# Gate values in spare columns of a PSUM bank, and the quantisation grid on the vector engine in the last steps

## The chip, the cores and the metric

One core of a Trainium2 chip runs the kernel: TensorE (PE), VectorE (DVE), ScalarE (ACT), GpSimd (POOL) and SyncE (SP, which issues the transfers). The metric is the device time of one execution in microseconds, as the median of several runs. The inputs are 16 batches of 100 tokens with 256 features, and for each batch 361 context rows with 256 features.

## The reference

Two layers of cross-attention, each with a feed-forward part. Cut to what matters here:

```python
x = x + xattn0(layernorm(x), ctx)      # 16 heads, q.k/4, top-32 of 361 keys, softmax over these, @ Wo.T + bo
# feed-forward 0, on xf = layernorm(x) as 100 tokens a batch
scores = sigmoid(xf @ gate_w.T)                       # (tokens, 8)
_, sel = top_k(scores + expert_bias, 2)
top_scores = take_along_axis(scores, sel)
routed_in = (xf[token_ids] * scores_sorted[:, None])  # bf16, 2 experts a token
h = square(relu(routed_in @ w_up[e].T)); routed_out = h @ w_down[e].T
x = x + sum over the 2 experts + square(relu(xf @ shared_w_up.T)) @ shared_w_down.T
x = x + xattn1(layernorm(x), ctx)      # rope on q and k, softmax over all 361 keys, @ W_o.T
# feed-forward 1: blocks of 32 columns, scale = max|.| / 7.5
xq = nearest value on the FP6 (e2m3) grid of layernorm(x) / scale
x = x + (xq * scale) @ wd.T + bias     # wd: the weight, quantised in the same way
```

## The kernel before

**One program, five streams.** Nothing is scheduled by a compiler: for each engine a function `step` writes that engine's instructions in their final order, with semaphores where one engine needs another's result. `run_steps` calls it for the steps −1 to 18. A step has 28 ticks (k) and takes up to five batches at once, each in another stage (`st.batch(lag)`):

- `prep`, batch s+1: layer norm, query, key and value projections.
- `att0`, batch s: attention of layer 0, in 13 tiles of up to 128 rows (16 heads × 100 tokens). PE writes the scores, DVE finds the top 32 in four rounds of MAX8 and MATCH_REPLACE (L1145, L1166), ACT and POOL make the weights from what is left, PE transposes them and multiplies by V.
- `mid`, batch s−1: output projection of layer 0, layer norm, gates, the experts and the shared part, and the keys of layer 1.
- `att1`, batch s−2: attention of layer 1. For each tile DVE takes the negated maximum (nb<-S, L1075), ACT the exponential (E, L954), PE transposes E into a bank (TB), ACT reads that out (PT, L784), and PE multiplies by V into bank C1 (`second_weighted`, L572).
- `tail`, batch s−3: output projection of layer 1, and the quantised feed-forward part.

In steps 3 to 14 all five stages run. Step 15 is the last with `att0` (and top-k). Step 16 has mid 15, att1 14 and tail 13; step 17 has att1 15 and tail 14; step 18 has only tail 15.

**The gates.** PE computes the eight gate logits of 100 tokens into a PSUM bank at tick 9. ACT makes `gexp` = exp(−logit) at tick 10 (L857). Then DVE's `gating(st, q)`, whose seven pieces q = 45 to 51 stand one by one between the MAX8 and MATCH_REPLACE of ticks 11 and 12: `gsc` = gexp + 1 (L1103), its reciprocal (L1106), `gbias` = gsc + expert bias (L1109), the eight values sorted, `gtop` (L1112), a copy of the two largest to `gkeys` (L1115), their marks in `gmark` (L1118), and `gates` = gsc where it is marked, else 0 (L1123). The last sets `gates_ready`, for which ACT (XE, L891) and POOL (XE, L1289) wait at tick 13: each scales the tokens by four experts' gates. All of gexp, gsc, gbias, gtop, gkeys, gmark and gates are SBUF tiles of 100 partitions. Beside this, POOL does the rope multiply of the keys at tick 11 (KS, L1283).

**Bank C1.** It holds 512 columns. `second_weighted` writes columns 0 to 399, a quarter of the heads after the other (`quads_of(t)`); ACT copies these at tick 4 of the step after a batch's last tile, and `turn_back` (L518) writes the transposed result over columns 0 to 511 of rows 0 to 99. DVE normalises that into CX1 (`normalise`, at h = 13 of `side`, L992) and sets `cx1_ready`. Before the next batch's first quarter is written, PE waits for this.

**The quantised rows.** `side(st, h)` is DVE's list of small work, two entries (h) a tick. For the tail it finds block maxima and scales (h = 25 to 27), the power of two of each value (h = 32, L1024) and its maximum with 1 (h = 34, L1028), which sets `binade_ready`. Ten operations of `on_grid` (L338) then round to the grid, the last of them multiplying by the scale and setting `xd_ready`; PE transposes the result (PB<-ident,QW, L528). POOL does the ten at ticks 18, 19, 20 and 22 (`GRID`) in all steps with `att1`, that is up to step 17; in step 18 DVE does them in one piece at h = 36.

Of the kernel before, what the change touches and what calls it, by code (L numbers as in the profile page):

```python
# [7 lines left out]
ALU = mybir.AluOpType  # L8
# [77 lines left out]
def wait(eng, sem, value):  # L86

    if value > 0:
        eng.wait_ge(sem, value)
# [32 lines left out]
def attention_ffn_kernel(nc, a, out):  # L122
    with ExitStack() as ctx:
        def sb(name, shape, dt=F32):
            return ctx.enter_context(nc.sbuf_tensor(name, shape, dt))
# [56 lines left out]
        X2 = [sb(f"X2_{q}", [TOK, DM]) for q in (0, 1)]  # L182
        X3 = sb("X3", [TOK, DM])
        X4 = [sb(f"X4_{q}", [TOK, DM]) for q in (0, 1)]
        gexp = sb("gexp", [TOK, NE])
        gsc = sb("gsc", [TOK, NE])
        gbias = sb("gbias", [TOK, 2 * NE])
        gtop = sb("gtop", [TOK, 8])
        gkeys = sb("gkeys", [TOK, 8])
        gmark = sb("gmark", [TOK, 2 * NE])  # L190
        gates = sb("gates", [TOK, NE])
# [12 lines left out]
        def pb(name):  # L204
            return ctx.enter_context(nc.psum_tensor(name, [P, 512], F32))
# [2 lines left out]
        S1 = pb("S1")  # L208
        TB = pb("TB")
        C0, C1 = pb("C0"), pb("C1")  # L210
        PA, PB = pb("PA"), pb("PB")


# [242 lines left out]
        def _(pe):  # L456
# [115 lines left out]
            def second_weighted(st, b, t):  # L572
                if b:
                    if 0 in quads_of(t):
                        wait(pe, cx1_ready, b.n(1))
                    if t == 0:
                        if not st.batch(1):
                            A.wait_read(pe, Step(st.off - 1), "v1_0")
                            B.wait_read(pe, Step(st.off - 1), "v1_2")
                    T.wait_read(pe, Step(b.off + 2 + (2 * t + SECOND + 2) // TICKS), ("pt1", t))  # L580
                    weighted(b, t, C1, PT1, V1, c1_full, quads_of(t), [range(q * PER_Q, (q + 1) * PER_Q) for q in range(NQ)])
# [198 lines left out]
        def _(act):  # L780
# [49 lines left out]
            def work(st, k):  # L830
# [14 lines left out]
                if mid:  # L845
                    if k == 5:
                        read_tokens(A, PA, st, "cx0T", CXT0, bv0)
                    if k == 6:
                        read_values(A, PA, st, "v1_1", V1[mid.par], 1)
                    if k == 7:  # L850
                        read_values(A, PA, st, "v1_0", V1[mid.par], 0)
                    if k == 9:
                        read_tokens(A, PA, st, "xn1T", XNT[1])
                    if k == 10:
                        wait(act, gates_ready, mid.n(1))
                        B.wait_full(act, st, "gate")
                        nc.scalar.activation(gexp[:, :], PB[0:TOK, 0:NE], ACT.Exp, scale=-1.0).then_inc(B.free, 1)  # L857
                        wait(act, hs_ready, mid.n(1))
                        read(A, st, "sh_up", [(HS[:, :, :], hidden(0), None)], ACT.Relu)
                if tail and k == 4:  # L860
# [101 lines left out]
        def _(dve):  # L962
            chain = [0]

            def link(ins):
                chain[0] += 1
                ins.then_inc(dve_chain, 1)
                return chain[0]
# [26 lines left out]
            def side(st, h):  # L995

                prep, att0, mid, att1, tail = (st.batch(x) for x in (-1, 0, 1, 2, 3))
                if tail:
                    if h == 12:
                        reciprocals(tail, C1, rec1, c1_turned, "r1")  # L1000
                    if h == 13:
                        normalise(C1, CX1, rec1, cx1_ready, "r1")
                    if h == 17:
                        B.wait_full(dve, st, "out1")
                        nc.vector.tensor_tensor(X3[:, :], PB[0:TOK, 0:DM], X2[tail.par][:, :], ALU.add).then_inc(B.free, 1)
                    if h == 18:
                        B.wait_read(dve, st, "out1")
                        layer_stats(X3[:, :], 3)
                    if h == 19:
                        layer_mv(3)  # L1010
                    if h == 25:
                        dve.wait_ge(xn_ready[3], tail.n(1, 1))
                        marks["q"] = link(nc.vector.tensor_reduce(qs[0:TOK, 0, 0:NB], XN[3][:, :].rearrange("p (b k) -> p b k", k=BLK),
                                                                  AX.X, ALU.max, apply_absolute_value=True))
                    if h == 26:
                        linked(marks["q"])
                        marks["q"] = link(nc.vector.tensor_scalar(qs[0:TOK, 1, 0:NB], qs[0:TOK, 0, 0:NB], 1.0 / FP6_MAX, 1e-30, ALU.mult, ALU.max))
                    if h == 27:
                        linked(marks["q"])
                        nc.vector.reciprocal(qs[0:TOK, 2, 0:NB], qs[0:TOK, 1, 0:NB]).then_inc(scale_ready, 1)  # L1020
                    if h == 32:

                        dve.wait_ge(y_ready, tail.n(1, 1))
                        marks["q"] = link(nc.vector.tensor_scalar(QW[1][:, :].bitcast(I32), QW[0][:, :].bitcast(I32),  # L1024
                                                                  0x7F800000, None, ALU.bitwise_and))
                    if h == 34:
                        linked(marks["q"])
                        nc.vector.tensor_scalar(QW[1][:, :], QW[1][:, :], 1.0, None, ALU.max).then_inc(binade_ready, 1)  # L1028
                    if h == 36 and not att1:

                        dve.wait_ge(binade_ready, tail.n(1, 1))
                        on_grid(nc.vector, link, linked, marks, QW, TOK, DM, xd_ready, range(10))
                    if h == 54:
                        B.wait_full(dve, st, "ff")
                        dve.wait_ge(x3b_ready, tail.n(1, 1))
                        dve.wait_ge(stored, tail.n(16, 16))
                        nc.vector.tensor_tensor(X4[tail.par][:, :], PB[0:TOK, 0:DM], X3[:, :], ALU.add).then_inc(B.free, 1)
                    if h == 55:
                        B.wait_read(dve, st, "ff")
                        dve.sem_inc(x4_ready, 1)  # L1040
# [54 lines left out]
            def gating(st, q):  # L1095

                mid = st.batch(1)
                if not mid:
                    return
                if q == 45:  # L1100

                    B.wait_read(dve, st, "gate")
                    marks["g"] = link(nc.vector.tensor_scalar(gsc[:, :], gexp[:, :], 1.0, None, ALU.add))  # L1103
                if q == 46:
                    linked(marks["g"])
                    marks["g"] = link(nc.vector.reciprocal(gsc[:, :], gsc[:, :]))  # L1106
                if q == 47:
                    linked(marks["g"])
                    marks["g"] = link(nc.vector.tensor_tensor(gbias[:, 0:NE], gsc[:, :], ebias[:, :], ALU.add))  # L1109
                if q == 48:  # L1110
                    linked(marks["g"])
                    marks["g"] = link(nc.vector.max(out=gtop[:, :], in_=gbias[:, 0:NE]))  # L1112
                if q == 49:
                    linked(marks["g"])
                    marks["g"] = link(nc.vector.tensor_copy(gkeys[:, 0:2], gtop[:, 0:2]))  # L1115
                if q == 50:
                    linked(marks["g"])
                    marks["g"] = link(nc.vector.match_replace(out=gmark[:, :], in_to_replace=gkeys[:, :], in_values=gbias[:, :], imm_value=PICKED))  # L1118
                if q == 51:

                    linked(marks["g"])
                    wait(dve, xe1_ready, mid.n(1))
                    nc.vector.scalar_tensor_tensor(gates[:, :], gmark[:, 0:NE], 0.5 * PICKED, gsc[:, :], ALU.is_ge, ALU.mult).then_inc(gates_ready, 1)  # L1123

            def step(st):

# [66 lines left out]
        def _(gp):  # L1193
# [57 lines left out]
            def step(st):  # L1251
                prep, att0, mid, att1, tail = (st.batch(x) for x in (-1, 0, 1, 2, 3))
                for k in range(TICKS):
# [58 lines left out]
                    if tail:  # L1312
                        if k == 10:
                            layer_norm(tail, X3[:, :], 3)
                        if k == 14:
                            gp.wait_ge(scale_ready, tail.n(1, 1))
                            scaled(QW[0], TOK, DM, XN[3][:, :], y_ready)
                        if k == 15:

                            gp.wait_ge(xn_ready[3], tail.n(1, 1))  # L1320
                            nc.gpsimd.tensor_tensor(X3[:, :], X3[:, :], bff[:, :], ALU.add).then_inc(x3b_ready, 1)
                        if k == 18 and att1:
                            gp.wait_ge(binade_ready, tail.n(1, 1))
                            settle()
                        if k in GRID and att1:
                            on_grid(nc.gpsimd, link, linked, marks, QW, TOK, DM, xd_ready, GRID[k])
                    if prep:
                        if k == 9:
# [95 lines left out]
```

## Time and profile before

| what | value |
|---|---|
| median of 3 runs | 1158.69 us (1155.79 to 1161.35) |
| the profiled execution: its own time, its span | 1158.25 us, 1156.5 us |
| PE busy | 969.7 us, 84% of the span |
| DVE busy | 1014.6 us, 88%, 3185 instructions |
| ACT busy | 756.7 us, 65% |
| POOL busy | 744.8 us, 64%, 1126 instructions |
| weight loads (PEld) busy | 655.5 us, 57% |
| chain that ended last | PE 48%, DVE 21%, ACT 14%, issue 10%, POOL 6% |

Busy shares are means over the whole span. The chain follows the last instruction back to what released it, step by step, and tells on which engines the time lies. In the page's 40 slices DVE is at 90% or more from the fourth to the thirty-sixth, and PE mostly over 80%; the first slices hold the start, in which weights are loaded and quantised, and the last four the steps 16 to 18, where DVE falls to 20 to 40%.

### The profile page before, as it was taken

How to read it: one execution, taken by the hardware profiler on the slowest of the kernel's cores; microseconds unless marked ns; L12 is line 12 of the kernel's file. 1: busy time of each engine (PE TensorE's matmuls, PEld its weight loads, DVE VectorE, ACT ScalarE, POOL GpSimd, SP SyncE). 2: the span in 40 equal slices, each digit the busy share in tenths (PEclk: the TensorE clock that was granted, in tenths of full speed). 3: DMA queues.
4: the chain of work that ended last, by engine and by line, in shares of the span. 5: the costliest groups of instructions: out<-in, count | busy, mean ns of one | idle time of the engine just before them, and what ended most of it. 6: DMA issues, size and time to landing. Idle time of an engine off the chain costs nothing.

```text
span 1156.5 us, 26040 instructions
## 1 busy us (share of the span) xinstructions
PE 969.7 (84%) x8388; PEld 655.5 (57%) x8388; DVE 1014.6 (88%) x3185; ACT 756.7 (65%) x1690; POOL 744.8 (64%) x1126
## 2 busy tenths in 40 slices
PE   4667788888888988889898988889888988878873
PEld 2435565665656666665655666565656666555542
DVE  3889999999999999999999999999999999994323
ACT  2646577676867767686867667686867767575631
POOL 2636564675777776675777767676776767665551
PEclk8569899999999999999999999999999999999976
DMA  6410000001010100101010000101010000000000
GB/s 212 138 39 30 22 26 9 27 14 38 15 34 17 35 6 15 35 14 38 14 34 18 28 12 14 37 14 38 15 35 17 27 12 14 22 14 21 4 5 7
DMA packets 25984, 33.84 MB, mean 29 GB/s; under 512 B 3538, under 2 KB 23290, under 8 KB 25850
## 3 DMA queue, kind: packets, MB, share of 16 engines
q1 hardware_dynamic: 25850, 32.18, 9.1%
q8 instruction: 69, 1.13, 0.4%
q14 instruction: 65, 0.53, 0.2%
HBM read 22.98 MB, written 1.64 MB: 21 GB/s over the span
## 4 chain that ended last, share of the span: by engine, by line
PE 48%; DVE 21%; ACT 14%; issue 10%; POOL 6%; DMA 0%; SPq 0%; DVEq 0%; ACTq 0%; POOLq 0%; another core or an unknown queue 0%
PE PA L458 11%; PE PB L458 10%; DVE V L1145 8%; PE S L458 8%; PE TB L505 8%; DVE R L1166 7%; PE S0a L458 3%; PE C L458 3%; PE S0b L458 2%; ACT XE L891 2%; ACT ER L815 2%; ACT E L929 2%; ACT PT L784 2%; DVE gkeys L1115 2%; POOL WT L1249 1%
## 5 line engine op out<-in xcount | busy, mean ns | idle before, releaser
L1166 DVE MATCH_REPLACE8 R<-V,R 128x361 f32<-128x361 f32 (+1 forms) x624 | 318.3, 515 | 0.0
L1145 DVE MAX8 V<-R 128x8 f32<-128x361 f32 (+1 forms) x624 | 299.8, 517 | 3.0
L1249 POOL TENSOR_TENSOR WT<-E,ER 128x361 f32<-128x361 f32 (+1 forms) x208 | 198.3, 958 | 107.4 <-ACT ER L815 106.7
L784 ACT ACTIVATE PT<-TB 128x384 f32<-128x384 f32 (+1 forms) x416 | 198.6, 477 | 96.4 <-PE TB L505 95.3
L458 PE MATMUL S<-K,QB 128*128 128x361 f32 (+1 forms) x424 | 166.9, 482 | 3.6 <-POOL QB L1223 3.6
L1075 DVE TENSOR_REDUCE nb<-S 128x1 f32<-128x361 f32 (+1 forms) x196 | 101.3, 517 | 57.9 <-PE S L458 57.8
L505 PE MATMUL TB<-ident_sb,WT 128*128 128x128 f32 (+1 forms) x624 | 106.9, 282 | 25.5 <-POOL WT L1249 24.5
L505 PE MATMUL TB<-ident_sb,E 128*128 128x128 f32 (+1 forms) x624 | 106.6, 280 | 24.6 <-ACT E L954 17.2
L815 ACT ACTIVATE ER<-R,nb 128x361 f32<-128x361 f32 (+1 forms) x208 | 122.7, 593 | 2.0 <-DVE R L1166 2.0
L954 ACT ACTIVATE E<-S,nb 128x361 f32<-128x361 f32 (+1 forms) x196 | 109.9, 561 | 16.1 <-DVE nb L1075 14.6
L1263 POOL TENSOR_SCALAR nb<-V 128x1 f32<-128x1 f32 (+1 forms) x208 | 38.5, 192 | 110.6 <-DVE V L1145 89.0
L458 PE MATMUL S0a<-K,QB 64*128 64x361 f32 (+1 forms) x216 | 98.6, 538 | 10.4 <-ACT E L929 9.8
L505 PEld LDWEIGHTS TB<-ident_sb,WT 128*128 128x128 f32 (+1 forms) x624 | 73.9, 146 | 56.3 <-issue 29.9
L505 PEld LDWEIGHTS TB<-ident_sb,E 128*128 128x128 f32 (+1 forms) x624 | 68.8, 143 | 62.8 <-issue 28.2
L458 PE MATMUL C<-PT,V 128*17 128x100 f32 (+1 forms) x3072 | 90.4, 254 | 4.9 <-ACT PT L784 4.9
L458 PE MATMUL S0b<-K,QB 64*128 64x361 f32 x192 | 88.2, 541 | 6.7 <-ACT E L929 6.6
L1212 POOL TENSOR_SCALAR rstd<-mv 100x1 f32<-100x1 f32 x64 | 15.1, 237 | 114.6 <-DVE mv L984 112.0
L458 PEld LDWEIGHTS C<-PT,V 128*17 128x17 f32 (+1 forms) x3072 | 63.0, 98 | 30.7 <-issue 20.9
L458 PE MATMUL PA<-ctxT,wk_sb 128*128 128x361 f32 x192 | 73.0, 505 | 4.7 <-ACT QR L784 3.5
L1145 DVE MAX8 V<-S0a 128x8 f32<-128x361 f32 (+1 forms) x104 | 54.6, 525 | 20.1 <-PE S0b L458 20.1
L458 PEld LDWEIGHTS S<-K,QB 128*128 128x128 f32 (+1 forms) x424 | 65.8, 192 | 11.2 <-issue 4.1
L458 PE MATMUL PA<-XET,w_up_sb 128*128 128x100 bf16 x768 | 48.2, 208 | 27.6 <-ACT HR L784 16.5
(170 smaller groups left out, 2189.3 us busy)
## 6 DMA issues: line engine op xcount, KB each, us to landing
ctxT<-in_ctxT SPq DMA_DIRECT2D x32, 361.0 KB, 3.1
KS<-KP SPq DMA_DIRECT2D x32, 180.5 KB, 2.2
PT<-in_w_up SPq DMA_DIRECT2D x4, 704.0 KB, 5.9
PT<-in_w_down SPq DMA_DIRECT2D x8, 256.0 KB, 3.8
Xin<-in_x SPq DMA_DIRECT2D x16, 100.0 KB
QR<-QR SPq DMA_DIRECT2D x32, 50.0 KB, 1.8
out<-X SPq DMA_DIRECT2D x16, 100.0 KB
PT<-in_w_down SPq DMA_DIRECT2D x8, 96.0 KB, 3.9
```

The costliest lines, as they stand in the source:

```text
L458: return nc.tensor.matmul(o, l, r, start=start, stop=stop)
L505: last = nc.tensor.transpose(TB[:, c * P:c * P + n], src[0:n, c * P:(c + 1) * P], ident[0:n, 0:n])
L784: last = nc.scalar.activation(dst, src, func if bias is None else ACT.Identity, **({} if bias is None else {"bias": bias}))
L815: nc.scalar.activation(ER[alt(b, t)][0:n, :], r_of(t)[0:n, :], ACT.Exp, bias=nb0_of(t)).then_inc(er_ready, 1)
L891: last = nc.scalar.activation(XE[:, e, :], XN[1][:, :], ACT.Copy, scale=gates[:, e:e + 1])
L929: nc.scalar.activation(E[ebuf(b, t)][0:n, :], S0[q][0:n, 0:KEYS], ACT.Exp, bias=nb0_of(t)).then_inc(e0_ready, 1)
L954: nc.scalar.activation(E1[q][0:n, 0:KEYS], s1_bank(b, t)[0:n, 0:KEYS], ACT.Exp, bias=nb1[0:n, t:t + 1]).then_inc(e1_ready, 1)
L1075: nc.vector.tensor_reduce(nb1[0:n, t:t + 1], s1_bank(b1, t)[0:n, 0:KEYS], AX.X, ALU.max, negate=True).then_inc(nb1_ready, 1)
L1145: ins = nc.vector.max(out=V8[0:n, q, r, :], in_=src)
L1166: ins = nc.vector.match_replace(out=r_of(t)[0:n, :], in_to_replace=V8[0:n, q, r, :], in_values=src, imm_value=GONE)
L1249: nc.gpsimd.tensor_tensor(WT[q][0:n, 0:KEYS], E[ebuf(b, t)][0:n, :], ER[q][0:n, :], ALU.subtract).then_inc(w0_ready, 1)
L1263: nc.gpsimd.tensor_scalar(nb0_of(t), V8[0:n, q, 0, 0:1], -1.0, 1.0, ALU.mult, ALU.mult).then_inc(nb0_ready, 1)
```

## The change

Three things change.

1. `gexp`, `gsc` and `gtop` are no SBUF tiles any more but slices of eight columns of bank C1, at columns 400, 408 and 416 of rows 0 to 99. `gbias`, `gkeys`, `gmark` and `gates` stay in SBUF.
2. Two waits guard these columns. ACT waits for the tail's `cx1_ready` ahead of the gates' exponential. PE waits for this step's `gates_ready` ahead of the tile of `second_weighted` that writes the first quarter (tile 3, tick 13, or tick 14 for the last two batches).
3. The grid runs on POOL only in steps with `att0`. In steps 16, 17 and 18 it runs on DVE, two operations at each of h = 36 to 40.

```diff
@@ sb tiles
-        gexp = sb("gexp", [TOK, NE])
-        gsc = sb("gsc", [TOK, NE])
-        gtop = sb("gtop", [TOK, 8])
@@ PSUM banks
         C0, C1 = pb("C0"), pb("C1")
+        G0 = NH * TOK // PER_Q
+        gexp, gsc, gtop = (C1[0:TOK, G0 + n * NE:G0 + (n + 1) * NE] for n in range(3))
@@ PE, second_weighted
                     if 0 in quads_of(t):
                         wait(pe, cx1_ready, b.n(1))
+                        if st.batch(1):
+                            pe.wait_ge(gates_ready, st.batch(1).n(1, 1))
@@ ACT, work
                         wait(act, gates_ready, mid.n(1))
+                        if tail:
+                            act.wait_ge(cx1_ready, tail.n(1, 1))
                         B.wait_full(act, st, "gate")
-                        nc.scalar.activation(gexp[:, :], PB[0:TOK, 0:NE], ACT.Exp, scale=-1.0).then_inc(B.free, 1)
+                        nc.scalar.activation(gexp, PB[0:TOK, 0:NE], ACT.Exp, scale=-1.0).then_inc(B.free, 1)
@@ DVE, side
-                    if h == 36 and not att1:
-                        dve.wait_ge(binade_ready, tail.n(1, 1))
-                        on_grid(nc.vector, link, linked, marks, QW, TOK, DM, xd_ready, range(10))
+                    if 36 <= h < 41 and not att0:
+                        if h == 36:
+                            dve.wait_ge(binade_ready, tail.n(1, 1))
+                        on_grid(nc.vector, link, linked, marks, QW, TOK, DM, xd_ready, range(2 * (h - 36), 2 * (h - 35)))
@@ DVE, gating (and five more lines of this kind)
-                    marks["g"] = link(nc.vector.tensor_tensor(gbias[:, 0:NE], gsc[:, :], ebias[:, :], ALU.add))
+                    marks["g"] = link(nc.vector.tensor_tensor(gbias[:, 0:NE], gsc, ebias[:, :], ALU.add))
...
@@ POOL, step
-                        if k == 18 and att1:
+                        if k == 18 and att0:
                             gp.wait_ge(binade_ready, tail.n(1, 1))
                             settle()
-                        if k in GRID and att1:
+                        if k in GRID and att0:
                             on_grid(nc.gpsimd, link, linked, marks, QW, TOK, DM, xd_ready, GRID[k])
```

The other lines of the diff write `gexp`, `gsc` and `gtop` without `[:, :]` in the same way. The instructions of PE and ACT keep their order. DVE has 20 more, POOL 20 fewer.

DVE around the gates in a regular step, before; `C` is the bank C1, `S0a` and `S0b` are score banks:

```order
L1103 TENSOR_SCALAR gsc<-gexp 100x8
L1166 MATCH_REPLACE R<-V,R 128x361
L1106 RECIPROCAL gsc<-gsc 100x8
L1166 MATCH_REPLACE R<-V,R 128x361
L1109 TENSOR_TENSOR gbias<-gsc,ebias_sb 100x8
L1075 TENSOR_REDUCE nb<-S 128x1
L1145 MAX V<-S0a 128x8
L1112 MAX gtop<-gbias 100x8
L1145 MAX V<-S0b 128x8
L1115 COPY gkeys<-gtop 100x2
```

The same place of the change:

```order
L1107 TENSOR_SCALAR C<-C 100x8
L1170 MATCH_REPLACE R<-V,R 128x361
L1110 RECIPROCAL C<-C 100x8
L1170 MATCH_REPLACE R<-V,R 128x361
L1113 TENSOR_TENSOR gbias<-C,ebias_sb 100x8
L1079 TENSOR_REDUCE nb<-S 128x1
L1149 MAX V<-S0a 128x8
L1116 MAX C<-gbias 100x8
L1149 MAX V<-S0b 128x8
L1119 COPY gkeys<-C 100x2
```

Every instruction stands where it stood; only what the gate operations read and write is another.

DVE in step 17 before, with the score maxima of layer 1 (nb) of the last batch between the pieces of the tail's quantisation (QW):

```order
L1075 TENSOR_REDUCE nb<-S0a 128x1
L1024 TENSOR_SCALAR QW<-QW 100x256
L1028 TENSOR_SCALAR QW<-QW 100x256
L1075 TENSOR_REDUCE nb<-S 128x1
L1075 TENSOR_REDUCE nb<-S0a 128x1
```

The same place of the change:

```order
L1031 TENSOR_SCALAR QW<-QW 100x256
L1079 TENSOR_REDUCE nb<-S 128x1
L346 TENSOR_SCALAR QW<-QW 100x256
L348 TENSOR_TENSOR QW<-QW 100x256
L350 TENSOR_TENSOR QW<-QW 100x256
L352 TENSOR_TENSOR QW<-QW 100x256
L354 TENSOR_SCALAR QW<-QW 100x256
L356 TENSOR_TENSOR QW<-QW 100x256
L358 TENSOR_SCALAR QW<-QW 100x256
L360 TENSOR_TENSOR QW<-QW 100x256
L1079 TENSOR_REDUCE nb<-S0a 128x1
L362 TENSOR_TENSOR QW<-QW 100x256
```

Eight of the ten grid operations now stand between the maximum of tile 6 and that of tile 7, and the other two behind the latter.

## Rows read from the trace of the kernel before

**Rows 1.** Windows: length, busy of PE, PEld, DVE, ACT, POOL, PEclk, DMA, GB/s.

```profile
68.00:130.00 62.00, 48.67 (x376) 30.52 (x374) 61.49 (x199) 37.72 (x84) 32.68 (x53) 0.88 0.05 15
557.83:622.89 65.06, 57.67 (x526) 39.65 (x525) 62.42 (x200) 46.23 (x106) 46.03 (x70) 1.00 0.08 23
622.89:689.75 66.86, 59.65 (x526) 40.90 (x525) 62.78 (x200) 46.60 (x106) 46.03 (x70) 0.97 0.08 23
```

**Rows 2.** Views of two lines: count, ns min/median/max, first and last start.

```profile
L1115 DVE COPY gkeys<-gtop x16: 143/1626/1673, 106.0 to 1069.5; 100x2 f32<-100x2 f32 x16
...
L992 DVE TENSOR_TENSOR CX<-C,rec x32: 395/405/425, 90.7 to 1136.4; 100x256 f32<-100x256 f32 x32
```

**Rows 3.** Timeline of step 8: start, duration, engine, line, operation [idle before <-releaser].

```profile
555.00 1.72 POOL L1283 TENSOR_TENSOR KS<-KS,rope_s_sb 128x722 f32<-128x722 f32 x1
...
555.12 1.63 DVE L1115 COPY gkeys<-gtop 100x2 f32<-100x2 f32 x1
```

**Rows 4.** Groups by form, line L1145: busy us, mean ns, idle before.

```profile
L1145 DVE MAX8 V<-R 128x8 f32<-128x361 f32 x576 | 274.5, 516 | 0.0
...
L1145 DVE MAX8 V<-S0a 128x8 f32<-128x361 f32 x96 | 50.4, 525 | 20.1 <-PE S0b L458 20.1
```

**Rows 5.** Timeline of step 8, behind the gates.

```profile
557.83 0.26 DVE L1123 SCALAR_TENSOR_TENSOR gates<-gmark,gsc 100x8 f32<-100x8 f32 x1
...
559.62 0.71 PE L458 MATMUL C<-PT,V 128*17 128x100 f32 x24
...
559.86 1.69 ACT L891 ACTIVATE XE<-XN,gates 100x256 bf16<-100x256 f32 x4
...
564.73 0.49 ACT L784 ACTIVATE PT<-TB 128x384 f32<-128x384 f32 x1
...
564.81 0.52 DVE L1075 TENSOR_REDUCE nb<-S 128x1 f32<-128x361 f32 x1
...
565.36 0.56 ACT L954 ACTIVATE E<-S,nb 128x361 f32<-128x361 f32 x1
...
566.30 0.57 ACT L784 ACTIVATE HR<-PA 128x500 bf16<-128x500 f32 x1
...
567.02 0.61 PE L458 MATMUL PA<-XET,w_up_sb 128*128 128x100 bf16 x10 [1.08 <-ACT HR L784]
...
574.23 0.54 DVE L1075 TENSOR_REDUCE nb<-S 128x1 f32<-128x361 f32 x1 [0.53 <-PE S L458]
```

**Rows 6.** Timeline of step 1, the two gate operations on DVE.

```profile
104.55 0.55 DVE L1109 TENSOR_TENSOR gbias<-gsc,ebias_sb 100x8 f32<-100x8 f32 x1
...
105.98 0.79 DVE L1115 COPY gkeys<-gtop 100x2 f32<-100x2 f32 x1
```

**Rows 7.** Timeline of step 15.

```profile
1011.06 1.29 DVE L1109 TENSOR_TENSOR gbias<-gsc,ebias_sb 100x8 f32<-100x8 f32 x1
...
1013.45 0.55 PE L505 MATMUL TB<-ident_sb,E 128*128 128x128 f32 x3 [1.13 <-ACT E L954]
```

**Rows 8.** Timeline of step 16.

```profile
1071.63 1.71 ACT L891 ACTIVATE XE<-XN,gates 100x256 bf16<-100x256 f32 x4 [0.41 <-DVE gates L1123]
...
1084.52 0.54 DVE L1075 TENSOR_REDUCE nb<-S0a 128x1 f32<-128x361 f32 x1 [3.58 <-PE S0a L458]
```

**Rows 9.** Timeline of step 17, around the grid.

```profile
1119.79 0.53 DVE L1075 TENSOR_REDUCE nb<-S 128x1 f32<-128x361 f32 x1 [1.41 <-PE S L458]
...
1121.78 0.49 ACT L784 ACTIVATE PT<-TB 128x384 f32<-128x384 f32 x1 [0.66 <-PE TB L505]
...
1122.17 0.56 ACT L954 ACTIVATE E<-S0a,nb 128x361 f32<-128x361 f32 x1
...
1126.25 0.39 PE L528 MATMUL PB<-ident_sb,QW 100*128 100x100 f32 x2 [1.13 <-POOL QW L367]
```

**Rows 10.** Timeline of step 18, the first and the eighth grid operation on DVE.

```profile
1146.29 0.29 DVE L347 TENSOR_SCALAR QW<-QW 100x256 f32<-100x256 f32 x1
...
1149.11 0.42 DVE L361 TENSOR_TENSOR QW<-QW 100x256 f32<-100x256 f32 x1
```

More of the change, by code:

```diff
@@ L1102, in gating @@
                     B.wait_read(dve, st, "gate")
-                    marks["g"] = link(nc.vector.tensor_scalar(gsc[:, :], gexp[:, :], 1.0, None, ALU.add))
+                    marks["g"] = link(nc.vector.tensor_scalar(gsc, gexp, 1.0, None, ALU.add))
                 if q == 46:
                     linked(marks["g"])
-                    marks["g"] = link(nc.vector.reciprocal(gsc[:, :], gsc[:, :]))
+                    marks["g"] = link(nc.vector.reciprocal(gsc, gsc))
                 if q == 47:
                     linked(marks["g"])
-                    marks["g"] = link(nc.vector.tensor_tensor(gbias[:, 0:NE], gsc[:, :], ebias[:, :], ALU.add))
+                    marks["g"] = link(nc.vector.tensor_tensor(gbias[:, 0:NE], gsc, ebias[:, :], ALU.add))
                 if q == 48:
                     linked(marks["g"])
-                    marks["g"] = link(nc.vector.max(out=gtop[:, :], in_=gbias[:, 0:NE]))
+                    marks["g"] = link(nc.vector.max(out=gtop, in_=gbias[:, 0:NE]))
                 if q == 49:
@@ L1122, in gating @@
                     wait(dve, xe1_ready, mid.n(1))
-                    nc.vector.scalar_tensor_tensor(gates[:, :], gmark[:, 0:NE], 0.5 * PICKED, gsc[:, :], ALU.is_ge, ALU.mult).then_inc(gates_ready, 1)
+                    nc.vector.scalar_tensor_tensor(gates[:, :], gmark[:, 0:NE], 0.5 * PICKED, gsc, ALU.is_ge, ALU.mult).then_inc(gates_ready, 1)
             def step(st):
```

## The prediction, made before the changed kernel was run

> **What bounds the kernel now.** The page comes first: the vector engine (DVE) is busy for 88% of the span and the tensor engine (PE) for 84%, and the chain that ended last lies on PE for 48% and on DVE for 21%. Two engines with little room share the path, so each change has to be priced in the stage where it stands. The table of windows gives the stages [rows 1]. Step 1 is DVE's: 61.49 us busy of 62.00. A regular step (there are twelve, 3 to 14) takes 65.06 us, in which DVE works 62.42 and PE 57.67. One of the two that take longer takes 66.86 us with nearly the same work and a granted clock of 0.97.
>
> The view of one line shows what the change is about [rows 2]. The copy of two sorted values takes 143 ns at best and 1626 ns in the median. The timeline of step 8 tells why [rows 3]: it starts at 555.12 us and ends at 556.75; GpSimd's (POOL's) multiply of KS runs from 555.00 to 556.72. A DVE operation between small SBUF tiles is held until POOL's ends, and everything behind it in DVE's order waits as well. Operations with one operand in PSUM do not show this: the normalise of the context (CX<-C,rec) takes 395 to 425 ns in all 32 cases, beside busy POOL steps too [rows 2].
>
> **The change, part by part.**
>
> *The held operations.* The copy now reads the PSUM bank, and so does the addition of the expert bias, the other one that was held (0.55 us in step 1, 1.29 in step 15 [rows 6, 7]). Both stand at the same place in DVE's order. I take that they are no longer held, because CX never is [rows 2]. A regular step then saves 1626 − 143 = 1.48 us of DVE time.
>
> *The price of PSUM.* No row shows an eight-column operation on PSUM. The nearest is the search for eight maxima: 525 ns from a bank against 516 from SBUF [rows 4], so 9 ns, and seven operations cost 0.06 us a step. Below, nothing: no row shows PSUM cheaper. I take zero. The Trainium skill, "VectorE: DVE Perf Modes", section "The TRN2 errata — SBUF-src ops pay a fixed extra latency per instruction", gives VectorE 58 cycles ahead of its elements from SBUF and 120 from PSUM at 0.96 GHz; that is an estimate of 65 ns for each operation and 0.45 us a step. The 9 ns of these rows speak against it; by it the sum below would be near −3.4 instead of −4.7 us.
>
> *What a regular step gains.* Most of the 1.48 us goes nowhere. DVE waits 0.53 us for PE's scores at 574.23 as it is [rows 5], and a DVE that arrives there earlier waits longer. The gates have slack as well: they are written from 557.83 to 558.09, and the scaling by them (XE, on the scalar engine, ACT) starts at 559.86 without a wait [rows 5]. One place passes on to PE. ACT reads PT at 564.73 and starts the exponential E only at 565.36, 0.63 us later, just after DVE's maximum nb of 564.81 [rows 5]; where nothing was late the same two are 0.39 us apart (1121.78 and 1122.17 [rows 9]). So 0.24 us comes from the late DVE. Behind E in ACT's order stands HR (566.30), for which PE waits 1.08 us at 567.02 [rows 5]. With nb 1.48 us earlier, the 0.24 us goes, twelve times: −2.9. Bounds: 0, if PE loses it at a later wait for another engine, and 1.48 a step (rival C).
>
> *Step 1.* It is bound by DVE [rows 1], and what DVE saves carries: 0.79 − 0.15 for the copy and 0.55 − 0.15 for the addition [rows 6], −1.0. Bounds 0 and −1.0. Step 2 I count at zero, as the regular ones without the late E; PE sets its pace.
>
> *Step 15.* The addition takes 1.29 us [rows 7] in place of 0.15, and PE waits 1.13 for the exponential that waits for DVE behind it [rows 7]: −1.1. Bounds 0 and −1.1.
>
> *Step 16.* XE waits 0.41 us for the gates [rows 8], and the copy ahead of them is held here as well: −0.4. Bounds 0 and −0.4.
>
> *The two new waits* cost nothing. PE's first multiply into the quarter of C1 that is turned back over the spare columns runs at 559.62, 1.53 us after the gates [rows 5]; as DVE saves time, that slack grows. If the gates were later than this, PE would stall with all its scores behind it, and with them DVE; gates that come earlier exclude that. ACT's wait asks for the normalise of the older batch's context, which in DVE's order stands several places ahead of the operations that read the exponential; were it late, ACT's next evictions would stand behind it. Other removed and added instructions: none on PE, ACT or the DMA queues.
>
> *The grid in step 16* moves from POOL to DVE: ten operations, two at a time, between score maxima. DVE waits 3.58 us for scores at 1084.52 [rows 8], and eight of the ten take 3.24 us (1146.29 to 1149.53 in step 18 [rows 10]). Zero; if the cover fell short, DVE would reach that maximum late by some tenths.
>
> *The grid in step 17.* Here POOL's grid ends a wait of PE's, 1.13 us at 1126.25 [rows 9]: on DVE the last result comes earlier, and this wait goes. But eight operations stand ahead of the maximum of tile 7. DVE is free for them at 1120.32, when nb of 1119.79 ends [rows 9]; 3.24 us later and with 0.53 for the maximum itself it is ready at 1124.1 less the overlap of neighbours, say 1124.0, and E, which started at 1122.17 [rows 9], starts 1.8 us later. PE alternates with these exponentials, so it arrives 1.8 late where it waited 1.13. Net +0.7 us. Bounds: −1.1 (DVE's lateness hidden behind PE's scores) and +1.8 (the 1.13 comes back at the next wait). I take the difference since both lie on the same alternation. Step 18 had the grid on DVE before and is not changed but for two operations at a time; 0.
>
> **Sum:** −1.0 − 2.9 − 1.1 − 0.4 + 0.7 = −4.7 us. The profiled execution took 1158.25 us, so 1153.55; the median of the runs shown is 0.44 above it, 1158.69, which gives **1154.0**.
>
> **The rivals.**
>
> *B: the clock comes back.* Two of the twelve steps take 66.86 instead of 65.06 us, at a mean granted clock of 0.97 [rows 1]: for some microseconds the clock falls to its lower level, 1.2 GHz instead of 2.4. Both falls come soon after PE's wait of 1.08 [rows 5], which shrinks to 0.84. For it: less idle time of PE right ahead of the fall. Against: the other ten steps have the same wait and no fall. If one or both go, 1.8 us each: 1152.2 or 1150.4. 0.27.
>
> *C: DVE is the bound.* DVE's 62.42 us busy of 65.06 [rows 1] speak for it; if all of 1.48 came through in twelve steps, 17.8 us replace 2.9 and the time is 1154.0 − 14.9 = 1139.1. Against: the wait of 0.53 us [rows 5], and others like it after it, in which DVE is the earlier one. 0.07.
>
> *D: slower by the clock.* The other direction of B: PE comes to its waits at other times, and the clock falls in more steps than the two. Each costs 1.8 us [rows 1]; from three more on (5.4 against 4.7) the kernel is slower than before, with four more it is 1161.2. For: two falls in twelve equal steps show that the margin is thin. Against: PE waits less, not more. 0.08.
>
> *E: the copy is held all the same.* The change would not do what it says, since the copy still writes an SBUF tile (gkeys), and the addition writes gbias and reads the bias there. Against: CX writes SBUF and reads one operand there and is never held [rows 2]. Then only step 17's +0.7 stays: 1159.4. 0.06.
>
> *F: the edges don't pay.* Steps 1, 15 and 16 lose what they gain at the next wait for another engine: −2.9 + 0.7, so 1156.5. For: three of four of these terms come from one wait each. 0.10. The page's 65 ns per operation would end near here (an estimate of 1155.3, from "VectorE: DVE Perf Modes").
>
> **How the numbers follow.** My forecast A has 0.42; its own range is 1152 to 1155.5. The range asked for takes B in with one or both falls gone and a small part of C's gain, down to 1148.5, and F and E, up to 1159.5; outside lie C, D and a remainder, under 0.2. A measurement of this kernel can tell about 0.5%, 5.8 us, from no change: faster begins below 1152.9, slower above 1164.5. A is faster by that much in about a third of its cases (0.15), B in nearly all (0.23), C in all (0.07): 0.45. Slower takes D with six or more falls and a step 17 that goes wrong: 0.04. The rest, 0.51, can't be told from no change.
>
> **What would show it.** Right: the copy at about 0.15 us in all sixteen steps and the addition under 0.2; DVE's wait at the place of 574.23 grown by over a microsecond; E 0.39 after PT and PE's wait for HR near 0.84; a regular step of 64.8 us; in step 17 the maximum of tile 7 behind eight grid operations and no PE wait for the quantised rows. Wrong: a regular step under 64 us (C), a copy that is still held (E), other windows with the clock below 1 (B, D), or a step 17 that is shorter than before.

## The result, and the profile after

The changed kernel takes **1146.33 us** (median of 6 runs, 1144.51 to 1149.11) against 1158.86 for the kernel before on the same chip: ratio 0.9891, interval 0.987 to 0.9912. Run again later as e10 it took 1148.56, ratio 0.9914 (0.9891 to 0.9937). It is faster by about 1%; the forecast was 1154.0, with a range from 1148.5 to 1159.5. The measured time lies below that range. The profiled execution of the changed kernel took 1149.11 us with a span of 1146.9, so its trace has 9.6 of the 12.5 us; the other 2.9 us are mostly that this execution was the longest of the six. The first gates come at 105.6 to 110.8 us in the fourteen traces of this study, whichever kernel it is, so single executions differ by some microseconds ahead of the work that was changed.

The page of the changed kernel, its busy times and the chain by engine:

```profile
span 1146.9 us, 26039 instructions
PE 958.1 (84%) x8388; PEld 648.9 (57%) x8388; DVE 1000.3 (87%) x3205; ACT 754.2 (66%) x1690; POOL 730.7 (64%) x1106
PE 54%; DVE 17%; ACT 16%; issue 9%; POOL 3%; DMA 0%; SPq 0%; ACTq 0%; DVEq 0%; another core or an unknown queue 0%; POOLq 0%
```

DVE has 14.3 us less work, although 20 grid operations came to it, and its share of the chain fell from 21 to 17%.

The views of four gate lines of the changed kernel (count, ns min/median/max, first and last start) answer to [rows 2]:

```profile
L1119 DVE COPY gkeys<-C x16: 130/142/159, 107.4 to 1060.5; 100x2 f32<-100x2 f32 x16
L1113 DVE TENSOR_TENSOR gbias<-C,ebias_sb x16: 143/151/167, 106.4 to 1058.5; 100x8 f32<-100x8 f32 x16
L1110 DVE RECIPROCAL C<-C x16: 194/200/216, 105.8 to 1058.3; 100x8 f32<-100x8 f32 x16
L1116 DVE MAX8 C<-gbias x16: 149/159/167, 106.9 to 1060.3; 100x8 f32<-100x8 f32 x16
```

Nothing is held any more: the copy takes 159 ns at most, where its median was 1626, and the addition 167. In all traces together 99 of these copies and additions took over 0.4 us, all with SBUF sources, and each ended 20 to 30 ns behind an operation of POOL's (96 times the multiply of KS). The 256 with a source in PSUM took 167 ns at most, 111 of the 128 copies among them wholly beside the same multiply. A third operation had been held in part, which the forecast did not count: the last one of the gates (`gates`), 256 ns in the median, now takes 152 (394 in e4, which leaves its source gsc in SBUF, and 146 in e5, which does not).

The table of windows of the changed kernel (columns as in [rows 1]), from the gates of step 8 to those of step 9, and of the step in which the clock had fallen before:

```profile
553.39:618.18 64.79, 57.82 (x525) 39.79 (x524) 61.20 (x199) 46.22 (x106) 45.99 (x70) 1.00 0.08 23
618.18:682.96 64.78, 57.81 (x525) 39.79 (x524) 61.23 (x199) 46.18 (x106) 46.00 (x70) 1.00 0.08 23
```

The first is 0.27 us shorter than its counterpart in [rows 1], the second 2.08, and its granted clock is 1.00 in place of 0.97. One window from the gates of step 3 to those of step 16 shows that the clock fell nowhere in it:

```profile
229.25:1060.98 831.73, 736.85 (x6731) 506.10 (x6730) 771.92 (x2494) 589.28 (x1338) 585.33 (x877) 1.00 0.07 23
```

The timeline of step 8 of the changed kernel, where [rows 5] showed the late exponential, and three waits of DVE behind it:

```profile
561.78 0.48 ACT L785 ACTIVATE PT<-TB 128x384 f32<-128x384 f32 x1
...
562.15 0.57 ACT L957 ACTIVATE E<-S,nb 128x361 f32<-128x361 f32 x1
...
563.08 0.59 ACT L785 ACTIVATE HR<-PA 128x500 bf16<-128x500 f32 x1
...
563.82 0.61 PE L457 MATMUL PA<-XET,w_up_sb 128*128 128x100 bf16 x10 [0.82 <-ACT HR L785]
...
560.69 0.53 DVE L1079 TENSOR_REDUCE nb<-S 128x1 f32<-128x361 f32 x1 [0.30 <-PE S L457]
...
566.03 0.53 DVE L1079 TENSOR_REDUCE nb<-S 128x1 f32<-128x361 f32 x1 [0.62 <-PE S L457]
...
571.02 0.53 DVE L1079 TENSOR_REDUCE nb<-S 128x1 f32<-128x361 f32 x1 [0.70 <-PE S L457]
```

E starts 0.37 us after PT (0.63 before), and PE's wait for HR is 0.82 (1.08). DVE now waits for scores at two places where it did not, and longer at the third.

Step 17 of the changed kernel, with the grid's eight operations ahead of the maximum at 1112.61:

```profile
1112.61 0.53 DVE L1079 TENSOR_REDUCE nb<-S0a 128x1 f32<-128x361 f32 x1
...
1113.17 0.56 ACT L957 ACTIVATE E<-S0a,nb 128x361 f32<-128x361 f32 x1 [1.69 <-DVE nb L1079]
...
1113.79 0.55 PE L504 MATMUL TB<-ident_sb,E 128*128 128x128 f32 x3 [1.54 <-ACT E L957]
...
1115.77 0.34 PE L527 MATMUL PB<-ident_sb,QW 100*128 100x100 f32 x2
```

PE's wait for the quantised rows (1.13 us in [rows 9]) is gone, and one of 1.54 us for the late exponential has come.

**Where the 9.6 us of the trace came from.** The gates themselves were late by the hold in the kernel before, so the stretches are measured from PE's first multiply of the gate logits in one step (PB<-gate_sb,XNT) to that in the next. Up to the one of step 1 the changed kernel is 2.2 us later (104.1 us against 101.9; 100.7 to 105.3 in the fourteen traces, so this is scatter). From step 1 to 2: −2.2 (57.04 to 54.85). From 2 to 3: 0.0. Nine of the regular steps: −2.5 together, 0.24 to 0.42 each. The three regular steps that hold a fall of the clock before: −1.9 (step 3), −1.9 (step 9) and −1.8 (from step 14 to 15). From step 15 to 16: −0.8. From there to the transpose of step 16's quantised rows: −1.8. From there to the end: +1.2. Without the scatter at the start the change is worth 11.8 us between these two traces, and 12.3 between e1 and e10, the second traces of the same two kernels.

### The profile page after: what moved, and what is told of

The parts are those of the page before. It is cut to its first block, busy times and chain, and to the rows that moved or that the text cites. A ratio compares the mean times of both kernels' runs of the same rounds, so it can differ in the third digit from the quotient of the medians.

```text
span 1146.9 us, 26039 instructions
## 1 busy us (share of the span) xinstructions
PE 958.1 (84%) x8388; PEld 648.9 (57%) x8388; DVE 1000.3 (87%) x3205; ACT 754.2 (66%) x1690; POOL 730.7 (64%) x1106
## 3 DMA queue, kind: packets, MB, share of 16 engines
q8 instruction: 69, 1.13, 0.4%
## 4 chain that ended last, share of the span: by engine, by line
PE 54%; DVE 17%; ACT 16%; issue 9%; POOL 3%; DMA 0%; SPq 0%; ACTq 0%; DVEq 0%; another core or an unknown queue 0%; POOLq 0%
PE PA L457 14%; PE PB L457 11%; PE TB L504 9%; PE S L457 8%; DVE V L1149 7%; DVE R L1170 6%; PE S0a L457 4%; PE C L457 3%; PE S0b L457 3%; ACT PT L785 3%; ACT E L932 2%; ACT E L957 2%; ACT XE L894 2%; ACT ER L816 2%; PE PA L527 2%
## 5 line engine op out<-in xcount | busy, mean ns | idle before, releaser
L457 PE MATMUL S<-K,QB 128*128 128x361 f32 (+1 forms) x424 | 163.5, 474 | 3.6 <-POOL QB L1227 3.6
L457 PE MATMUL S0a<-K,QB 64*128 64x361 f32 (+1 forms) x216 | 96.1, 526 | 10.8 <-ACT E L932 10.1
L457 PE MATMUL S0b<-K,QB 64*128 64x361 f32 x192 | 85.9, 528 | 6.7 <-ACT E L932 6.7
```

The lines of the kernel that those rows point to most:

```text
L457: return nc.tensor.matmul(o, l, r, start=start, stop=stop)
```

## The experiments

Two theories stood against each other from the first two traces on. **W**: the copy's hold made DVE late, PE waited longer for it, and the clock fell behind such waits; freed of the hold, PE waits less and keeps its clock. **Z**: the falls of the clock are an accident of one execution. Others (G, P, C) are named in the expectations; C is that of the prediction.

### e1: the kernel before, once more

No edit.

> The kernel before, unchanged, for a second trace. In the first one the granted clock fell to its lower level in steps 3, 9, 14 and 16 (at 240, 632, 994 and 1076 us), 1.7 us of clock lost each time, right behind a PE wait of 1.0 to 1.8 us. Theory W (the waits of PE in this order cause the falls): falls again in several of the steps 3 to 16, three or more, and a ratio of 1.00. Theory Z (the falls are an accident of one execution and explain nothing of the result): none or one, at other places, with the same time of about 1158.

Measured: 1159.4 us, ratio 1.0003 (0.9987 to 1.0019). The table of windows of e1 around four falls, and its timeline ahead of them:

```profile
241.50:245.00 3.50, 3.50 (x17) 2.54 (x16) 2.35 (x8) 3.05 (x7) 1.33 (x3) 0.51 0.03 7
634.00:637.50 3.50, 3.50 (x11) 2.25 (x9) 2.36 (x8) 2.92 (x7) 1.79 (x2) 0.51 0.00 0
995.50:999.50 4.00, 3.92 (x15) 2.53 (x16) 3.79 (x14) 1.52 (x4) 1.87 (x2) 0.57 0.00 0
1077.50:1081.50 4.00, 3.67 (x26) 2.50 (x23) 0.00 (x0) 1.90 (x3) 3.51 (x6) 0.57 0.01 4
```

```profile
241.37 0.50 PE L458 MATMUL PA<-XET,w_up_sb 128*128 128x100 bf16 x5 [1.06 <-ACT HR L784]
...
633.44 0.34 PE L458 MATMUL PA<-XET,w_up_sb 128*128 128x100 bf16 x4 [1.06 <-ACT HR L784]
...
995.58 0.39 PE L528 MATMUL PA<-ident_sb,CX 100*128 100x100 f32 x2 [1.83 <-DVE CX L992]
...
1075.05 0.55 PE L505 MATMUL TB<-ident_sb,E 128*128 128x128 f32 x3 [1.02 <-ACT E L954]
1076.99 0.61 PE L458 MATMUL PA<-XET,w_up_sb 128*128 128x100 bf16 x10 [1.04 <-ACT XET L784]
```

The falls stand in the same four places of the program as in the first trace, each some 3.4 us long and each right behind a PE wait of a microsecond or more. At half the clock for 3.4 us, 1.7 us of clock are lost. Z is out: the falls belong to the kernel before. (The third is at tick 5 of step 15; the expectation calls it step 14, after the gates ahead of it.)

### e2: the PSUM part alone; e3: the grid part alone

e2 is the changed kernel with the grid's conditions of before, e3 the kernel before with those of the change:

```diff
e2, from the changed kernel (and the same for k == 18):
-                    if 36 <= h < 41 and not att0:
+                    if h == 36 and not att1:
...
-                        if k in GRID and att0:
+                        if k in GRID and att1:
```

> The gate values in PSUM, the grid on POOL as before (DVE in step 18 only). Theory W and the hold: the regular steps of the changed kernel (64.8 us, copy 0.14 us), no fall of the clock in steps 3 to 16, and step 17 without the 0.85 us that the changed kernel lost behind step 16: about 1145.5, ratio 0.988 to 0.989. Rival G (the grid on DVE is what gains, in steps 16 and 17): no faster than 1155, ratio above 0.996.

> The grid on DVE in steps 16 and 17, the gate values in SBUF. Hold: the copy lasts 1.6 us as before, regular steps of 65.06 with falls of the clock, and step 17 longer by 0.7 to 0.9: about 1159.6, ratio 1.0007. Rival G: clearly faster, ratio under 0.995.

Measured: e2 1147.08, ratio 0.9906 (0.9886 to 0.9925), no fall between 141 us and 1088, regular steps of 64.77 to 64.96. e3 1158.48, ratio 1.0015 (0.9996 to 1.0034); steps of 65.06 as before, 66.72 for the one with a fall, and falls at 695, 1009, 1019 and 1074 us. The gain is the PSUM part's, and G is out. The grid part moves the places of the falls a little, and in the medians its cost can't be told from nothing. In the traces DVE adds the product of step 17's quantised rows (X<-PB,X) 57.46 us after the last gates in the changed kernel and 56.70 in e2: 0.76 later.

### e4: only the sorted values in PSUM; e5: only the exponential and reciprocals

```diff
e4, from e2:
-        gexp, gsc, gtop = (C1[0:TOK, G0 + n * NE:G0 + (n + 1) * NE] for n in range(3))
+        gtop = C1[0:TOK, G0:G0 + NE]
+        gexp = sb("gexp", [TOK, NE])[:, :]
+        gsc = sb("gsc", [TOK, NE])[:, :]
e5, from e2:
-        gexp, gsc, gtop = (C1[0:TOK, G0 + n * NE:G0 + (n + 1) * NE] for n in range(3))
+        gexp, gsc = (C1[0:TOK, G0 + n * NE:G0 + (n + 1) * NE] for n in range(2))
+        gtop = sb("gtop", [TOK, 8])[:, :]
```

> Of the three PSUM tiles only the sorted values, so that the copy reads PSUM; exponential and reciprocals in SBUF, the grid as before. Hold on the copy alone in steps 3 to 14: the regular steps as with all three, 64.8 us; the bias addition is held in steps 1, 2 and 15 (0.55, 1.6, 1.3 us), so steps 1 and 15 lose 0.4 and 1.1 us of the gain: about 1147, ratio 0.990. Rival P (all seven operations gain from PSUM, not the copy alone): regular steps stay above 65.0 and the ratio above 0.995.

> The counterpart of e4: exponential and reciprocals in PSUM, the sorted values in SBUF again, so that the copy reads SBUF; grid as before. Hold: the copy lasts about 1.6 us again in steps 3 to 14, the bias addition never more than 0.2; regular steps of 65.06 and falls of the clock in some of them, step 15 keeps its 1.1 us: about 1157, ratio 0.998 to 1.000. Rival P: regular steps of 64.8, ratio under 0.993.

Measured: e4 1149.11, ratio 0.992 (0.9902 to 0.9939); e5 1155.98, ratio 0.9979 (0.9964 to 0.9995). The two gate lines in e4 and, below, in e5:

```profile
L1120 DVE COPY gkeys<-C x16: 134/142/159, 105.4 to 1059.3; 100x2 f32<-100x2 f32 x16
L1114 DVE TENSOR_TENSOR gbias<-gsc,ebias_sb x16: 144/149/1597, 103.9 to 1057.5; 100x8 f32<-100x8 f32 x16
```

```profile
L1119 DVE COPY gkeys<-gtop x16: 140/1610/1666, 107.3 to 1068.6; 100x2 f32<-100x2 f32 x16
L1113 DVE TENSOR_TENSOR gbias<-C,ebias_sb x16: 143/148/166, 106.3 to 1066.6; 100x8 f32<-100x8 f32 x16
```

Each operation is free where its source lies in PSUM. With its source in SBUF the copy is held in the median, and the addition in some steps. With the copy free (e4) the regular steps are 64.78 us, with the copy held (e5) 65.06 with two falls, at 242 and 764 us. P is out; the copy alone carries most of the gain. In the interval to the gates of step 15, e4 has 64.43 us where e2 has 63.68: the held addition is worth 0.75 there. e4's trace has a fall of the clock as well, at 1066 us in step 16, where its copy is free.

### e6 and e7: the lost time put back as other work

Behind the copy, in steps 3 to 14 of e2, DVE gets maxima over a scratch tile, two of 300 columns in e6 and three of 455 in e7. By how much later DVE's next operation starts than in e2, this work takes 0.74 us and 1.60 us, a little more than the 0.67 and 1.48 that were meant:

```diff
                 if q == 49:
...
+                    if 3 <= st.off <= 14:
+                        for n in range(3):
+                            nc.vector.tensor_reduce(late_o[:, n:n + 1], late[:, :], AX.X, ALU.max)
```

> e2 with 0.67 us of other work on DVE (two maxima over 300 columns of a scratch tile) behind the copy in steps 3 to 14. Hold and late E: 0.67 is less than the 1.24 us by which the maximum ahead of E now comes early, so the regular step stays at 64.8, no fall comes back, 1146 to 1147. Rival C (DVE is the bound): each of 12 steps is 0.67 longer, 8 us, 1155.

> e2 with 1.48 us of other work on DVE (three maxima over 455 columns) behind the copy in steps 3 to 14: what the hold took, put back without a hold. Theory W: E late by 0.24 again, regular step 65.06, PE's wait for HR 1.07, falls of the clock back in about two of the steps 3 to 13: 1152 to 1154. Rival (the falls went for another reason than DVE's lateness in these steps): 65.06 but no fall, about 1150.

Measured: e6 1145.77, ratio 0.9889 (0.9862 to 0.9917); e7 1152.21, ratio 0.9951 (0.9925 to 0.9976). The timelines of e6 (first line) and of e7, and e7's windows before and in its fall:

```profile
550.20 0.83 DVE L1123 TENSOR_REDUCE late_o<-late 128x1 f32<-128x300 f32 x2
```

```profile
549.86 1.68 DVE L1123 TENSOR_REDUCE late_o<-late 128x1 f32<-128x455 f32 x3
...
756.94 0.25 PE L459 MATMUL PA<-XET,w_up_sb 128*128 128x100 bf16 x2 [1.06 <-ACT HR L787]
```

```profile
750.00:757.00 7.00, 4.97 (x57) 3.17 (x49) 7.00 (x25) 6.01 (x14) 4.94 (x10) 1.00 0.18 53
757.50:761.00 3.50, 3.50 (x11) 2.25 (x9) 2.33 (x8) 2.94 (x7) 1.77 (x2) 0.51 0.03 7
```

e6's work costs nothing: regular steps of 64.78, no fall. So DVE is not the bound there, and C is out. e7's brings back the step of 65.04, the wait for HR of 1.06 and two falls, at 757 behind that wait and at 1068 in step 16. In the regular steps it is DVE's lateness that does it, with the gate values in PSUM all the while; by what DVE is late does not matter. The fall in step 16 is another matter, since nothing was added there.

### e8 and e12: PE's waits filled in the kernel before

PE multiplies an identity matrix into columns that nobody reads, ahead of a wait.

```diff
 def expert_up(st, u):
...
+                if u == 1:
+                    for n in range(5):
+                        mm(C1[:, 424:512], ident[:, :], ident[:, 0:88])
                 A.wait_free(pe, st, f"up{u}")
e12, beside that, at tick 5:
+                        if st.off == 15:
+                            B.wait_read(pe, st, "k1b")
+                            for n in range(8):
+                                mm(PB[:, 0:88], ident[:, :], ident[:, 0:88])
                         pe.wait_ge(cx0_ready, mid.n(1, 1))
```

> The kernel before, with five multiplies on PE into unread columns of C1 ahead of the wait for HR (1.08 us at 567.02), so that PE idles less there. Theory W: the falls in steps 3 and 9, each right behind this wait, go while the regular step stays at 65.06; those of steps 14 and 16, behind other waits, may stay: 1.7 us for each that goes, 1154 to 1156. Rival (the falls depend on when PE comes there, not on its idle time): falls in steps 3 and 9 as before, 1158 or more.

> e8 with eight more multiplies (into bank PB, which nobody uses there) at the one place where its clock still fell: tick 5 of step 15, ahead of PE's wait of 1.83 us for the normalised context (994 us in the kernel before). The changed kernel has this same wait and no fall there, so it is open whether the idle time or the moment decides. Theory W: with the wait filled, no fall is left from step 3 to the gates of step 16, and up to 1.7 us less than e8: 1154 to 1155. Rival (the moment decides): a fall at about 993 to 997 as in e8.

Measured: e8 1155.88, ratio 0.9979 (0.9956 to 1.0001); e12 1154.73, ratio 0.9963 (0.9942 to 0.9985). By its time alone e8 can't be told from no change; its trace tells more. The copy is held as ever (1608 ns in the median), but all steps from the gates of step 3 to those of 14 take 64.9 to 65.2 us, and the falls behind HR are gone (first line). That at 994 stayed, and the one of step 16 is gone too. In e12 the fall at 994 went as well: the windows of e12 there show a clock of 1.00 (second and third line).

```profile
233.62:985.00 751.38, 680.83 (x6209) 473.12 (x6208) 722.95 (x2287) 538.05 (x1218) 530.96 (x801) 1.00 0.08 23
...
990.00:995.00 5.00, 4.92 (x36) 3.86 (x35) 5.00 (x17) 3.67 (x9) 4.59 (x6) 1.00 0.00 0
995.00:1000.00 5.00, 4.29 (x23) 3.11 (x23) 5.00 (x19) 1.71 (x6) 0.52 (x2) 1.00 0.01 2
```

But e12 has falls at 1010 and at 1072 to 1079 instead, behind other waits of steps 15 and 16. So W holds for the regular steps. In steps 15 and 16 it isn't shown: there, filling one more wait moved the falls to other places.

### e9, e10, e11: the step-17 grid back on POOL, the change again, and e2 with the filler

```diff
e9, from the changed kernel:
-                    if 36 <= h < 41 and not att0:
+                    if 36 <= h < 41 and not att0 and (mid or not att1):
-                        if k in GRID and att0:
+                        if k in GRID and att1 and (att0 or not mid):
```

> The changed kernel with the grid on POOL again in step 17 alone (DVE in steps 16 and 18). From the last gates to the end e2 (POOL in 16 and 17) took 84.97 us, the changed kernel 85.92, the kernel before 85.07. If the 0.95 is step 17's, as forecast: 85.0 here, and a time 0.9 below the changed kernel's, about 1145.5. If step 16's grid costs it: 85.9.

> The changed kernel, unchanged, for a second trace beside e9 on the same chip. Theory W: again no fall of the clock in steps 3 to 16, regular steps of 64.8, 85.9 from the last gates to the end; 1146 to 1147. If the first trace was a lucky one: falls in some of these steps, 1.7 us each.

> e2 with e8's five multiplies ahead of the wait for HR, to see whether the two gains add. Theory W: e2 has no falls left to lose in steps 3 to 16, and the multiplies fit into the remaining wait of 0.82 us: within 1.5 us of e2, about 1146. If the filler did something of its own in e8, beside the falls: 2 to 4 us below e2.

Measured: e9 1145.47, ratio 0.9898 (0.9871 to 0.9926); e10 1148.56, ratio 0.9914 (0.9891 to 0.9937); e11 1147.58, ratio 0.9916 (0.989 to 0.9943). e10's trace repeats the first one of the change: no fall from step 3 to the gates of step 16, regular steps of 64.78 to 64.98. From the last gates to the end it took 84.94 us, not 85.9: the product of step 17's rows is added late again (57.44 us after the gates, as 57.46). From the transpose of these rows to that of step 18's it took 24.2 us in place of 25.2, at a granted clock of 0.72 in place of 0.65. e9 took 83.58 there, less than forecast; 1.7 us of its clock's losses between 1087 and 1103 us are missing besides, so what the grid alone is worth stays at the 0.76 us of e2. By the medians the best version, e9, can't be told from the change. e11 gains nothing over e2, as W has it: its steps are 64.95, so the multiplies cost a little more than they fill, and a fall stands at 1071 us, in step 16.

## Why the prediction was wrong

The path came out nearly as worked; the clock did not. Each part of the forecast beside what the first two traces show, with the run that separates the hold from the clock:

| part | forecast | measured | from |
|---|---|---|---|
| step 1, the holds | −1.0 | −0.9 | 55.74 us to step 2 in e3 and in e4, 54.85 after |
| twelve regular steps, without falls | −2.9 | −3.2 | 8.1 less in all, 4.9 of it by three falls |
| step 15, the addition | −1.1 | −0.8 | 58.77 us to step 16 before, 58.76 in e4, 58.00 after |
| step 16, the hold | −0.4 | −1.1 | 23.21 us to the transpose in e8, 22.11 after |
| steps 17 and 18 | +0.7 | +1.2 | +0.3 between e1 and e10 |
| sum of the path | −4.7 | −4.8 | |
| clock, from step 1 to 2 | 0 | −1.3 | 57.04 us before, 55.74 in e3 and e4 |
| clock, falls in steps 3 and 9 | 0 | −3.4 | 66.7 us each before, 65.02 in e3 |
| clock, fall at 994 | 0 | −1.6 | 64.35 us from step 14 to 15 before, 62.77 in e3 |
| clock, fall in step 16 | 0 | −0.7 | 23.94 us to the transpose before, 23.21 in e8 |

So the clock, which the sum put at nothing, is 7.0 of the 11.8 us. Point by point:

- *The held operations*: right. 142 ns for the copy and 151 for the addition; e4 and e5 show that the source's place decides, each for itself. One case was missed, the addition of step 2 (1.60 us before, 0.16 after); it costs nothing, since from step 2 to 3 both kernels take 64.8 us.
- *The price of PSUM*: right. The reciprocal, which reads and writes PSUM, rose from 190 to 200 ns, and the search, which writes there, from 152 to 159, about the 9 ns of [rows 4]. The 65 ns of the estimate from the Trainium skill, "VectorE: DVE Perf Modes", section "The TRN2 errata — SBUF-src ops pay a fixed extra latency per instruction", do not appear: beside the 10 ns of the reciprocal, the addition that is not held went from 156 to 151 and the copy from 143 to 142.
- *What a regular step gains*: right, −0.24 forecast and −0.27 measured over twelve steps. The remainder of the 1.48 us became waits of DVE as said, though at three places (0.30, 0.62, 0.70) and not by a microsecond at one.
- *The two new waits*: right. In both traces of the change PE waits for no gates ahead of C1, and ACT's wait at the gates' exponential still ends with PE's logits.
- *Step 1*: right for the holds. Beside them PE lost 5.1 us of clock from step 1 to 2 in the trace of before and 3.4 in the change. Over the fourteen traces, 5.1 us were lost in five of the six whose copy was held in step 1, and 3.4 in the sixth (e3) and in all eight whose copy was free. So this goes with the hold, but no run was made for it.
- *Step 15*: the addition was priced too high. The gates of step 14 were late by the hold and those of step 15 were not, so the interval between them hides the cost of the fall at 994. Between PE's gate logits of these steps it stands out, in before, e3 (with the hold and no fall there) and the change:

```profile
943.09:1007.43 64.34, 56.38 (x514) 38.47 (x512) 60.83 (x192) 44.91 (x102) 45.48 (x70) 0.97 0.05 16
...
940.25:1003.02 62.77, 54.81 (x514) 37.59 (x512) 60.28 (x191) 44.84 (x102) 45.09 (x69) 1.00 0.05 17
...
936.75:999.26 62.51, 54.81 (x515) 37.59 (x513) 58.94 (x191) 44.65 (x101) 45.13 (x69) 1.00 0.05 17
```

- *Step 16*: too small, −0.4 for −1.1, from e8 and the changed kernel, neither with a fall there. I counted the wait of XE and missed PE's waits for the exponential ahead of it: 1.03 us at 1073.84 in the trace of before, 0.51 at the same place after. One line of the changed kernel shows it:

```profile
1064.37 0.44 PE L504 MATMUL TB<-ident_sb,E 128*128 128x128 f32 x2 [0.51 <-ACT E L957]
```

- *Step 17*: +0.7 forecast, and 0.76 at the addition of the product, by the mechanism given. At the end 0.9 of it was left in one trace, against e2, and nothing in the other, with the higher clock in step 18.
- **The step that failed is rival B**, "the clock comes back": "If one or both go, 1.8 us each: 1152.2 or 1150.4. 0.27." It was kept out of the sum as a thing of chance, on "the other ten steps have the same wait and no fall". e1 shows that the falls are part of the kernel before, at the same places in both traces; and there are four of them, not two, since I had searched only the regular steps. All four are gone in both traces of the change. They cost 1.7, 1.7, 1.6 and 0.7 us, and the clock from step 1 to 2 another 1.3. With B's two falls alone, at 1.7 us each, the forecast would have been 1150.6, still above both measured medians, 1146.33 and 1148.56.

How much of this is shown: the falls in steps 3 and 9 are the hold's, by way of DVE's lateness and PE's wait (e4, e5, e7, e8). Over all traces, eight falls stand behind the wait for HR in 60 regular steps where that wait was 1.06 to 1.10 us, and none in 108 where it was 0.82 to 0.83 or filled. The other 3.6 us of clock came with the change in both of its traces, but their cause isn't shown: e3, e5 and e7 have the late E in the regular steps and no fall at 994, and e4, e7 and e11 have the copy free in step 16 and a fall there.

What stays open: why, with the same wait of 1.06, only one or two steps in twelve fall, and not always the same ones once something ahead has moved; and why the wait of 1.83 us for the context in step 15 has a fall behind it in the kernel before and in e8, and none in the changed kernel, whose wait is as long. The wait for HR in step 15 is 1.72 to 1.73 us in ten traces, the change among them, with no fall behind it in any. In the regular steps less idle time of PE ended the falls (e4, e8) and more brought them back (e7), but over the whole program the length of a wait alone does not decide. That the moment of the wait matters too is argued from this and not shown.

## What to carry to other kernels

Look for tiny operations whose median is ten times their minimum, and for what runs on another engine at that moment; moving one operand to another memory can free them, at a price of some 10 ns. When a change shortens a wait of PE, go through the granted clock of the whole span in short windows first: here every fall from step 3 to step 16 stood behind a wait, though longer waits had none, and a quarter of a microsecond less waiting in twelve steps was worth 3.4 us of falls beside its own 3.2. Take a second trace of the kernel before, if one can be had, before a fall of the clock is called chance. And measure a stretch between operations that the change does not move: the gates of a late DVE hid a fall of 1.6 us.

## What the runs showed of the hardware that was not expected

A copy of two columns from SBUF was held for 1.6 us by a GpSimd multiply in another place of SBUF, and a copy of the same two columns from PSUM into the same tile beside the same multiply never (159 ns at most). The granted clock fell to half of full speed (0.51 in windows of 3.5 us) for about 3.4 us behind a PE wait of 1.06 us in 8 of 60 regular steps, and did not in any whose wait was 0.82. A fall of that length cost 1.6 to 1.7 us in steps 3, 9 and 15, 0.7 in step 16, and nothing to be seen at 1010 in e12 (58.54 us from step 15 to 16, against 58.76 in e4, which has no fall there). And 0.74 us of added work in each regular step on the engine with the largest busy share, 87%, cost nothing (e6), while 1.60 us cost some five in all (e7 against e2).
